# Layer 2's attention product computed transposed, and its feed-forward layer in three fp32r terms, in a graph attention kernel on eight cores

## The edit

- `O` is computed transposed: for each graph two products with the projected features as the stationary side and the turned probabilities as the moving one. `oT` and its copies fall away, and the ELU writes straight into `ot`.
- For the three two-graph units, `Ma`, `Mb` and `Y` are taken in three fp32r products of high and low parts. This adds the splitting of w1 and w2 (`fh`, `fl`), of the ELU's output (`oh`, `ol`) and of the ReLU's output (`rh`, `rl`) on ScalarE, VectorE and GpSimd.
- `Yi`, which turns `out + b2` back and puts it into PSUM, is now done for all five units, as two products of 128 columns for each graph; VectorE's sum (`Yb`) falls away, and the first layer norm steps read PSUM.
- The idle products are 12 at the start and 2 and 1 later, and the orders of all four engines are new. b2 is loaded as a column.

```diff
-ADDED_BY_PE = 3
+SPLIT_UNITS = 3
 BY_PE = 2
 FIRST_HEADS = (2, 3, 0, 1)
-WARM = (10,)
+WARM = (12, 2, 1)
 
 
 PE_ORDER = """
-    warm0@0 hT0@1 ab0@2 ab1@3 ab2@4 ab3@5 Q2@6 Q3 hT1@7 Q0@0 Q4@1 Q6@2 Q1 Q5 F0@7 F1@3 hT2@4 S0@5 F2@7 hT3@3 S1@4
-    S2@5 S3@7 F3@3 hT4@4 Q7 PT0@5 S4@7 F4@3 S5@4 PT1@5 S6@0 S7@6 PT2@7 W0@3 W1@1 PT3@5 W2@4 W3@2 PT4@7 G4@5 PT5@0
-    G5@3 G6@1 G7@7 G8@0 G9@5 G10@3 G11@1 W4@7 W5@6 W6@4 W7@0 Na0@2 Na1@7 Nb0 Nb1 W8@6 R0@5 W9@3 W10@1 W11@4 PT6@2
-    Na2@7 PT7@5 Nb2 Na3@0 P2_0@6 G12@3 G13@2 G14@5 O0@1 G15@6 Nb3 Na4@3 R1@2 Na5@7 W12@4 W13@5 W14@6 oT0@2 Nb4 W15@1
-    Nb5 P2_1@0 Na6@4 R2@5 O1@6 Ma0@0 Na7@3 Nb6 P2_2@2 Nb7 oT1@5 R3@1 Mb0@7 R4@6 O2@0 Y0@4 P2_3@2 Mb1@1 P2_4@5 oT2@7
-    O3@6 O4@3 Ma1@0 Ma2@2 Mb2@4 Y1@5 oT3@7 Y2@1 oT4@0 Ma3@6 Mb3@3 Mb4@4 Yi3@2 Yi4@7 Ma4@5 Y3 Y4
+    warm0@0 ab0@0 hT0@1 warm1@2 ab1@2 ab2@3 Q2@4 Q3 warm2@5 ab3@5 hT1@6 Q0@7 Q1 Q4@1 Q6@0 Q7 F0@2 F1@6 hT2@3 S0@7 F2@4
+    S1@5 Q5 hT3@2 S2@3 S3@6 F3@7 hT4@5 PT0@4 S4@2 S5@3 PT1@7 F4@6 W0@5 W1@1 W2@4 PT2@7 S6@0 PT3@6 W3@5 S7@7 G4@6 G5@2
+    G6@1 G7@3 Na0@4 Na1@0 Nb0 Nb1 W4@5 PT4@6 R0@2 W5@1 PT5@3 W6@7 PT6@4 W7@5 G8@6 G9@3 G10@2 PT7@1 G11@0 Na2@7 G12@4
+    G13@1 Na3@6 G14@3 W8@2 W9@0 P2_0@4 W10@1 G15@5 Nb2 Nb3 W11@2 O0@3 W12@4 R1@0 W13@5 W14@1 Na4@0 Na5@7 W15@2 P2_1@4
+    Nb4 Nb5 O1@5 Ma0@3 Mb0@4 R2@6 Na6@1 Na7@2 Nb6 P2_2@0 Nb7 R3@6 O2@7 R4@3 Ma1@5 Mb1@4 Yi0@0 P2_3@6 Yi1@1 Y0 O3@4
+    Ma2@7 P2_4@5 Mb2@3 Y1 O4@2 Yi2@6 Y2 Mb3@5 Ma3@4 Yi3@7 Yi4@3 Ma4@0 Mb4@2 Y3 Y4
 """.split()
 ACT_ORDER = """
-    aH0 hTe0 hTe1 whH0 whH1 whH2 whH3 LNr2 Fh0 Fh1 hTe2 LNr3 Su0 woH2 Fh2 hTe3 Se0 Su1 Su2 Su3 Fh3 Se1 Se2 Fh4 Su4
-    Se3 Su5 Se4 Se5 Wn0 Su6 We0 We1 PTe4 PTe5 Gh4 Gh5 Gh6 Wh0 Gh7 Wn2 Gh9 We2 Su7 Hh4 Wn3 Wn4 We3 We4 Wh1 We5 Wn6
-    Gh10 Se6 Wh4 Wn7 We6 We7 Se7 Ru0 We8 We9 Re0 PTe6 Wn10 Wn11 PTe7 We10 We11 Wh9 P2e0 Gh12 Gh13 On0 Nh2 Gh14 Ru1
-    Oe0 Wh11 We12 We13 Re1 We14 Wh13 Wh14 P2e1 Wn15 We15 Ru2 Wh15 Re2 On1 Oe1 Nh6 Ru3 Mbe0 Ru4 Re3 Re4 Oe2 Nh7 oTe2
-    On3 Oe3 Yn0 Oe4 oTe3 oTe4 Mae3 Mbe3 Mbe4 Yn1 Mae4
+    aH0 hTe0 hTe1 whH0 whH1 Qe0 Qe1 whH2 whH3 LNr2 Fh0 Fh1 Hh2 LNr3 Su0 Fh2 woH0 Su1 Se0 Se1 Fh3 Su2 Su3 hTe4 PTe0 Se2
+    Fh4 Se3 We0 Wn1 PTe2 We1 PTe3 We2 Su4 woH3 Su5 Wn3 We3 Gh4 Su6 Gh5 Wh3 Se4 Gh7 Se5 Su7 Hh4 Se6 Nh0 Se7 We4 Wn5
+    PTe5 Wh4 We5 Ru0 We6 PTe6 Gh8 PTe7 Gh9 Wn7 Re0 We7 Gh11 Wh6 Gh13 Wh7 We8 Wn10 Gh15 We9 Wh8 We10 Wh9 Wn11 We11 We12
+    Ru1 Nh2 Oe0 fh1 Re1 Wh10 We13 Wh12 oh0 Wn14 P2e1 Nh3 Wn15 We14 Wh13 We15 Wh15 Oe1 Ru2 Nh5 Mae0 Re2 oh1 Mbe0 Ru3
+    rh0 Nh6 Re3 Oe2 Mbe1 Mae1 Ru4 Nh7 P2e3 Re4 rh1 On3 Oe3 P2e4 Mae2 Mbe2 Yn0 On4 Oe4 Yn1 Mbe3 Mae3 Mae4 Mbe4
 """.split()
 DVE_ORDER = """
-    LNs0 LNr0 aL0 LNs1 wa0 wa1 LNr1 wa2 wa3 wa4 wa5 LNs2 wa6 wa7 LNb2 waS0 LNs3 MK0 Fl0 Fl1 LNb3 LNs4 woH0 woH1 Sm0
-    LNb4 Fl2 LNr4 Hh2 woH3 Sr0 Hh3 Sm1 Sm2 Fl3 hTe4 Sm3 Sr1 PTe0 Qe0 Qe1 Fl4 Sr2 Qe2 PTe1 Sm4 Sr3 Sm5 Qe3 PTe2 PTl2
-    Sr4 PTe3 Sr5 PTl3 Wn1 Wv0 Wv1 PTl4 PTl5 Gl4 Gl5 Gl6 Gl7 xb0 Gh8 Wv2 woL3 Gl8 Gh11 Wv3 Wh2 Wn5 Sm6 Wv4 Wv5 xb1
-    Wh3 Sm7 Wl3 Gl9 Wh5 Gl10 Gl11 Wv6 Sr6 Nd0 Nd1 Sr7 Nh0 Nh1 Wn8 Wv7 Sp7 Wl5 Rm0 Wn9 Wh6 Wh7 Wl6 Wl7 Wv8 Wv9 Wh8
-    PTl6 PTl7 Rr0 Wv10 Rp0 Wl8 Wl9 xb2 xb3 Wh10 Gl12 Gl13 Nd2 Wv11 Gh15 Nd3 Gl14 Gl15 Ov0 Wl11 Nh3 Rm1 Wn12 Wn13
-    Wv12 Wv13 Rr1 Wn14 Wh12 Rp1 Wl12 Wl13 Wv14 Nd4 Nd5 Nh4 oTe0 Wl14 Wv15 Nh5 Rm2 Wl15 Rr2 Rp2 Ov1 ob1 Mae0 Nd6 Nd7
-    P2e2 oTe1 Rm3 Rm4 On2 Rr3 Rr4 Rp3 Rp4 Ov2 P2e3 Yb0 P2e4 Yst0 On4 Mbe1 Ynb0 Mae1 ob2 Ov3 Ov4 Mbe2 Mae2 Yb1 Yst1
-    Yb2 ob4 Ynb1 Yst2 Yc2 Yst3 Yst4 Yc3 Yc4 Ye2 Ye3 Ye4
+    LNs0 aL0 LNr0 LNs1 wa0 wa1 LNr1 wa2 wa3 wa4 wa5 LNs2 wa6 wa7 LNb2 waS0 LNs3 MK0 Fl0 LNb3 hTe2 Fl1 LNs4 Sm0 LNb4
+    Fl2 Sm1 hTe3 Sr0 LNr4 woH1 Hh3 Fl3 Sr1 Sm2 Qe2 Sm3 PTe1 woH2 Qe3 Sr2 Wn0 Fl4 Sr3 Wv0 Wn2 PTl2 PTl3 Wv1 Wh0 Wv2 Wh1
+    Wh2 Sm4 Wl1 Wv3 Gl4 Sm5 Gh6 Sm6 Gl5 Gl6 Gl7 Sr4 Nd0 Sr5 Nd1 Sm7 Sr6 PTe4 Wn4 Sr7 Wv4 fh0 PTl4 PTl5 Wn6 Wv5 Nh1 Rm0
+    Wh5 Wv6 PTl6 PTl7 Gh10 Gl8 Gl9 Rr0 Gl10 Gh12 Gl11 Gl12 Rp0 Gl13 xb2 Wn8 Wv7 Wl6 Gh14 Wv8 Gl14 P2e0 Wn9 Wv9 Nd2 Nd3
+    Gl15 Wv10 Wn12 On0 Rm1 Wv11 Wh11 Wn13 Rr1 Wv12 Wv13 Rp1 Wl11 Ov0 fl0 Nd4 xb3 Wv14 On1 Nd5 Wv15 Nh4 Wh14 Rm2 Ov1
+    Rr2 Rp2 P2e2 Nd6 Nd7 Rm3 On2 rl0 Rr3 Rp3 Ov2 oh2 Rm4 Rr4 Rp4 Yst0 Ov3 ob3 Ynb0 rh2 rl2 Yst1 Ov4 ob4 Ynb1 Yst2 Yc2
+    Ye2 Yst3 Yc3 Yst4 Ye3 Yc4 Ye4
 """.split()
 POOL_ORDER = """
-    LNp0 LNp1 whL0 whL1 LNp2 LNp3 LNp4 Sp0 Hl2 Sp1 woL0 Sp2 whL2 Sp3 woL1 Sp4 Sp5 whL3 Hl3 woL2 Wl0 Wl1 Wl2 Wl4 Sp6
-    Hl4 Wl10 xb4 ob0 Yp0 ob3 Yg0 Yo0 Yp1 Yp2 Yg1 Yo1 Yp3 Yp4
+    LNp0 LNp1 whL0 LNp2 LNp3 LNp4 Hl2 Sp0 woL0 Sp1 whL1 woL1 Sp2 Sp3 whL2 woL2 xb0 Wl0 woL3 Wl2 Wl3 Hl3 whL3 Sp4 Sp5
+    Hl4 Sp6 Wl4 Sp7 Wl5 Wl7 Wl8 xb1 Wl9 Wl10 Wl12 ol0 Wl13 fl1 Wl14 Wl15 xb4 ol1 ob0 ob1 ol2 rl1 Yp0 ob2 Yg0 Yp1 Yo0
+    Yp2 Yg1 Yo1 Yp3 Yp4
 """.split()
...
-        b2_bc, gamma_bc, beta_bc = (sb(f"{t}_bc", [P, O2]) for t in ("b2", "gamma", "beta"))
+        b2_col = sb("b2_col", [P, KO])
+        gamma_bc, beta_bc = (sb(f"{t}_bc", [P, O2]) for t in ("gamma", "beta"))
...
+        w2_h, w2_l = as_matrix(pick_f1[:]), as_matrix(pick_f2[:])
+
         def flat(ap):
             return ap.rearrange("p a c -> p (a c)")
 
@@ -185,9 +192,6 @@
 
         def x_by_chunk(b):
...
+        def split_ffn(n):
+            return ((w1_f[:], w1_h, w1_l), (w2_f[:], w2_h, w2_l))[n]
+
+        def split_o(u):
+            first, count = UNITS2[u]
+            return graphs(ot, UNITS2[u]), h_h[:, first:first + count, :], h_l[:, first:first + count, :]
+
+        def split_relu(u):
+            half, place = divmod(u, GP)
+            return tuple(t.rearrange("p (b c) -> p b c", b=GP) for t in (
+                graphs(ht, UNITS2[u]).rearrange("p b k c -> p (b k c)"), pt_h[:, half, place, :], pt_l[:, half, place, :]))
...
         def o_bias_parts(u):
-            return y_of(UNITS2[u]), o_f(UNITS2[u]), b2_bc[:].unsqueeze(1).to_broadcast([P, UNITS2[u][1], O2])
+            count = UNITS2[u][1]
+            return (y_of(UNITS2[u]).rearrange("o b (k n) -> o b k n", k=KO),
+                    graphs(ot, UNITS2[u]).rearrange("o b (k n) -> o b k n", k=KO),
+                    b2_col[:].unsqueeze(1).unsqueeze(3).to_broadcast([P, count, KO, P]))
...
+        def wait_ffn(eng, _):
+            eng.wait_ge(ffn_loaded, 32)
+            eng.wait_ge(s_mm, B)
+
+        def wait_relu(eng, u):
+            wait_step(eng, ma_relu, f"Mae{u}")
+            wait_step(eng, mb_relu, f"Mbe{u}")
...
+                elif stage == "Yi" and n >= ALONE:
+                    pe.wait_ge(y_centred, sum(UNITS2[n]) - UNITS2[ALONE][0])
                 elif stage == "Yi":
-                    pe.wait_ge(y_centred, sum(UNITS2[n]) - UNITS2[ALONE][0])
+                    pe.wait_ge(y_norm, sum(UNITS2[n]))
                 elif stage == "R":
...
                 psum = free_bank(f"O{u}")
                 for b in range(UNITS2[u][1]):
                     wait_step(pe, n_copied, f"Nh{UNITS2[u][0] + b}")
-                    mm = pe.matmul(psum[:, b * O2:(b + 1) * O2], in_turn(p2, UNITS2[u])[:, b, :], in_turn(wh2, UNITS2[u])[:, b, :],
-                                   start=True, stop=True)
-                mm.then_inc(o_mm, 1)
-
-            def turn_o(u):
-                pe.wait_ge(o_elu, u + 1)
-                psum = free_bank(f"oT{u}")
-                for b in range(UNITS2[u][1]):
                     for k in range(KO):
                         at = (b * KO + k) * P
-                        mm = pe.transpose(psum[:, at:at + P], o_f(UNITS2[u])[:, b, k * P:(k + 1) * P], ident[:])
-                mm.then_inc(ot_mm, 1)
+                        mm = pe.matmul(psum[:, at:at + P], in_turn(wh2, UNITS2[u])[:, b, k * P:(k + 1) * P],
+                                       in_turn(p2, UNITS2[u])[:, b, :], start=True, stop=True)
+                mm.then_inc(o_mm, 1)
 
             def mlp_in(u, d):
-                wait_step(pe, ot_copied, f"oTe{u}")
-                if u == 0:
-                    pe.wait_ge(ffn_loaded, 32)
                 cols = slice(d * P, (d + 1) * P)
+                if u < SPLIT_UNITS:
+                    wait_step(pe, o_low, f"ol{u}")
+                    wait_step(pe, ffn_low, "fl0")
+                    _, o_h, o_l = split_o(u)
+                    three(by_graph(free_bank(f"M{'ab'[d]}{u}"), u, P),
+                          [(w1_h[:, k, cols], w1_l[:, k, cols], o_h[:, :, k * P:(k + 1) * P], o_l[:, :, k * P:(k + 1) * P])
+                           for k in range(KO)]).then_inc((ma_mm, mb_mm)[d], 1)
+                    return
+                pe.wait_ge(o_elu, u + 1)
                 whole(by_graph(free_bank(f"M{'ab'[d]}{u}"), u, P),
                       [(w1_f[:, k, cols], graphs(ot, UNITS2[u])[:, :, k * P:(k + 1) * P]) for k in range(KO)]
                       ).then_inc((ma_mm, mb_mm)[d], 1)
@@ -640,19 +665,32 @@
                 wait_step(pe, o_bias, f"ob{u}")
                 psum = free_bank(f"Yi{u}")
                 for b in range(UNITS2[u][1]):
```

(128 more changed lines are left out.)

35 lines of the change are left out of this document (15 added, 20 removed).

## What the kernel has to compute

```python
def _gat_heads(x, adj, W, a):            # x: [B,N,F], W: [H,F,O], a: [H,2O] -> [B,H,N,O]
    Wh = jnp.einsum('bnf,hfo->bhno', x, W)
    f1 = jnp.einsum('bhno,ho->bhn', Wh, a[:, :O])
    f2 = jnp.einsum('bhno,ho->bhn', Wh, a[:, O:])
    e = f1[:, :, :, None] + f2[:, :, None, :]
    e = jnp.where(e > 0, e, 0.01 * e)
    e = jnp.where(adj[None, None] > 0, e, -1e9)
    return jnp.einsum('bhnm,bhmo->bhno', softmax(e), Wh)

h = relu(layernorm(x))                               # x: [64,128,256] float32
h = elu(_gat_heads(h, adj, W_heads, a_heads))        # 4 heads of 256
h = transpose(h, (0, 2, 1, 3)).reshape(B, N, -1)     # [B,128,1024]
out = elu(_gat_heads(h, adj, W_out[None], a_out[None])[:, 0])   # 256 wide
y = relu(out @ w1 + b1) @ w2 + b2 + out              # w1, w2: 256 x 256
return x + layernorm(y) * ln_gamma + ln_beta
```

## Where the time went without the edit

| | |
|---|---|
| time before, median of 2 runs | 116.28 us (115.69 to 116.88) |
| profiled execution, its time | 116.3 us |
| its span (slowest core, core 7) | 113.6 us; the eight cores 112.1 to 113.6 us |
| busy in the span | TensorE 105.2 us (93%), VectorE 100.0 us (88%), ScalarE 68.3 us (60%), GpSimd 42.7 us (38%) |
| chain of work that ended last | TensorE 80%, VectorE 10%, DMA 4%, ScalarE 3% |
| mean granted TensorE clock | 0.970 on core 7, 0.980 to 0.994 on the others |

### Profiler output for the unedited kernel

One profiled execution on the slowest core, in us unless ns is written; L12 is line 12 of the kernel. 1 busy time (PEld: TensorE's weight loads), 2 busy tenths in 40 slices (PEclk: granted clock), 3 DMA queues, 4 the chain that ended last, 5 costly groups with the idle time before them and its releaser, 6 DMA issues.

```text
span 113.6 us, 2171 instructions; the slowest of 8 cores (112.1 to 113.6 us)
## 1 busy us (share of the span) xinstructions
PE 105.2 (93%) x697; PEld 93.8 (83%) x697; DVE 100.0 (88%) x287; ACT 68.3 (60%) x188; POOL 42.7 (38%) x47
## 2 busy tenths in 40 slices
PE   5879999999999999999999999999999999999900
PEld 2357878887998899999999989999999988889700
DVE  5499959999999999999999999579997979979691
ACT  3400848999999997794479552546477174714400
POOL 3110644088999903558000071230000000294880
PEclk9985999999999999999999999999999999999995
DMA  3999949500000000000000000000000000002025
GB/s 70 182 265 339 326 102 200 83 0 3 0 0 0 0 6 0 0 0 0 6 3 0 0 0 6 0 0 0 0 6 3 0 0 0 3 0 92 0 91 186
DMA packets 5406, 5.60 MB, mean 49 GB/s; under 512 B 644, under 2 KB 4740, under 8 KB 5396
## 3 DMA queue, kind: packets, MB, share of 16 engines
q1 hardware_dynamic: 5376, 5.44, 18.1%
q10 hardware_dynamic: 20, 0.03, 0.3%
HBM read 4.42 MB, written 1.05 MB: 48 GB/s over the span
## 4 chain that ended last, share of the span: by engine, by line
PE 80%; DVE 10%; DMA 4%; ACT 3%; issue 1%; DVEq 0%
PE bank L470 14%; PE bank L464 8%; PE bank L462 8%; PE bank L463 8%; PE bank L586 7%; PE bank L587 7%; PE bank L588 7%; PE bank L654 6%; DMA pt_f<-in_a_heads_row_dram 4%; PE bank L556 3%; PE bank L617 3%; PE bank L537 2%; PE bank L600 2%; DVE z_shift L892 2%; PE bank L627 2%; DVE ot L877 1%
## 5 line engine op out<-in xcount | busy, mean ns | idle before, releaser
L1100 POOL TENSOR_TENSOR rstd<-ve,half_power 128x2 f32<-128x2 f32 (+1 forms) x10 | 6.9, 693 | 32.2 <-DVE ve L818 32.2
L586 PE MATMUL bank<-wout_h,h_h 128*128 128x256 f32 x64 | 18.8, 293 | 0.0
L588 PE MATMUL bank<-wout_h,h_l 128*128 128x256 f32 x64 | 18.1, 282 | 0.0
L587 PE MATMUL bank<-wout_l,h_h 128*128 128x256 f32 x64 | 18.1, 282 | 0.0
L1134 POOL TENSOR_TENSOR h_l<-elu_out,h_h 128x512 fp32r<-128x512 f32 x5 | 6.6, 1328 | 18.9 <-DVE h_h L1056 12.1
L462 PE MATMUL bank<-g_h,wheads_h 128*128 128x256 f32 x48 | 13.7, 285 | 0.0
L464 PE MATMUL bank<-g_h,wheads_l 128*128 128x256 f32 x48 | 13.6, 283 | 0.0
L463 PE MATMUL bank<-g_l,wheads_h 128*128 128x256 f32 x48 | 13.6, 283 | 0.0
L726 ACT ACTIVATE elu_exp<-elu_exp 128x512 f32<-128x512 f32 x16 | 9.7, 628 | 6.2 <-DVE elu_exp L926 6.1
L701 ACT ACTIVATE z<-z,z_shift 128x128 f32<-128x128 f32 x32 | 12.4, 404 | 0.0
L587 PEld LDWEIGHTS bank<-wout_l,h_h 128*128 128x128 f32 x64 | 12.2, 191 | 0.1
(11 more groups left out here) (136 smaller groups left out, 293.3 us busy)
## 6 DMA issues: line engine op xcount, KB each, us to landing
z<-in_L_gnn_W_heads_dram SPq DMA_DIRECT2D x4, 256.0 KB, 5.8
elu_out<-in_L_gnn_W_out_dram SPq DMA_DIRECT2D x2, 512.0 KB, 8.5
x_in<-in_x_dram SPq DMA_DIRECT2D x3, 256.0 KB, 6.6
out_dram<-z SPq DMA_DIRECT2D x3, 256.0 KB, 2.2
w_f<-in_L_gnn_w_dram SPq DMA_DIRECT2D x2, 256.0 KB, 10.4
x_in<-in_x_dram SPq DMA_DIRECT2D x2, 128.0 KB, 2.9
ao_all<-in_L_gnn_a_out_dram SPq DMA_DIRECT2D x1, 256.0 KB, 11.8
out_dram<-z SPq DMA_DIRECT2D x2, 128.0 KB, 2.1
```

Of the source, the lines that this page charges most:

```text
L586: pe.matmul(psum, h1_h[:, p % 2, head, o, cols], wo_h[:, k, :], start=(k == 0), stop=False)
L587: pe.matmul(psum, h1_h[:, p % 2, head, o, cols], wo_l[:, k, :], start=False, stop=False)
L588: mm = pe.matmul(psum, h1_l[:, p % 2, head, o, cols], wo_h[:, k, :], start=False, stop=(k == KH - 1))
```

## Forecast, written ahead of the run

TensorE was taken as the bound from 30 us to its last product, with a VectorE tail behind. TensorE minus 0.6, tail about 1 saved, start 0.5 saved: minus 2.1 us, 114.2 us (112.2 to 116.6).

## On the chip

The kernel now needs 4.8% more time.

The changed kernel takes 121.16 us (median of 11 runs), the kernel before 116.87 us beside it: ratio 1.0478, 95% interval 1.0414 to 1.0542. It is slower by 4.8%, on all eight cores (spans 117.7 to 118.7 us, where they were 112.1 to 113.6 us). The ratio leaves out executions in which a lower clock slowed some of the cores, so it is not the quotient of the two medians, which is 1.037.

The account below looks back on a forecast made before the run.

Parts of the forecast that it names:

- The sum of prices on TensorE for the changed stages, minus 0.6 us: TensorE's added product times, turns dropped, idle products up to 0.7 us included: minus 0.2 to minus 0.9 us, likeliest minus 0.6.
- the longer chain of splits: ELU to ReLU with high and low parts: TensorE waits about 1 us in four end units, giving 118.2 us.
- The new orders win or lose 1 us in the first 30 us: First 30 us, where three engines are tied together: the new orders may win or lose another 1 us.
- VectorE loses three sums and two copies, and gains splits of about the same cost: VectorE's work: three sums and two copies fall away, splits of about the same cost come in.
- The tail saves about 1 us: Behind TensorE's last product: scalings and one centring moved ahead of the last moments should save about 1 us.
- The start saves 0.5 us: First eight fp32 records, slowed by low clock, lost 1.7 us; two more idle products should bring back 0.5 us.

## Looking back

### Why the prediction was wrong

The forecast was 114.2 us (112.2 to 116.6 us); it took 121.16 us.

**The main cause.** The new orders set GpSimd's elementwise work on SBUF at the times at which VectorE has its own operations on SBUF, and VectorE has to wait for GpSimd's to end. Between 17 and 46 us nine of its operations were held so and took 6.45 us longer than alone (a 0.42 us cast took up to 1.51 us, a 128x2 operation 1.22 us in place of 0.16 us). VectorE sets the pace there, so TensorE waited 4.1 us for VectorE in two places, and 0.3 us for GpSimd in a third, where it had not waited before. Three measurements show it. With the same changed computation in the old orders the kernel took 116.47 us, the same as before (116.11 us). With twelve of GpSimd's subtractions cut to one column, and only zeros written ahead of them, it took 116.07 us, where the same zeros with the full subtractions took 123.30 us. And the kernel of before, given eleven GpSimd subtractions whose result nobody reads, went from 116.11 to 120.28 us.

The sizes agree. From TensorE's first product with `rows` for the scores of the third graph to its last product of all, the kernel before took 86.8 us, or 85.9 us without a block product of 0.86 us that the new order has ahead of that place. The changed kernel took 90.1 us (on the five cores whose clock stayed up), and 85.9 us again with the subtractions cut short. So GpSimd's work cost 4.2 us there, about as much as the new waits.

**A smaller part has another cause.** In the kernel before, core 7 lost time at the start to a low clock, which hides that the changed kernel is also slower there: the scores of the third graph came at 19.2 us before and at 21.0 us changed (middle of the eight), 1.8 us later, of which the block product is 0.9 us. With the subtractions cut short it still came at 20.9 us. So about 1 us of the loss on most cores lies in the start and is not GpSimd's holding of VectorE; which of the new orders or the five more idle products it comes from is not shown.

The Trainium skill, page "SBUF — State Buffer", section "Who interferes with whom", says that VectorE and GpSimd share one pair of SBUF ports, that a VectorE cast or one-tensor operation on SBUF that runs in a two-port mode, or one with two SBUF inputs beside a GpSimd instruction that reads SBUF, contends with GpSimd, and that the one that comes first keeps the pair "for the whole instruction". The traces agree: casts, the `h_f` operations, the two-input subtraction and the two-input 128x2 operation were held, while the reductions (0.67 us at 38.46 and 41.55 us) and the ELU from PSUM (0.68 us at 35.37 us) kept their lengths.

**Step by step.**

- *The sum of prices on TensorE for the changed stages, minus 0.6 us: close.* The prices held: 0.12 us for an fp32r product, 0.22 us for an fp32 one of 128 columns. Counted over the same work (all that stands behind the projection's end, and the attention and feed-forward products of layer 2 that stand ahead of it) TensorE took 20.6 us instead of 20.9 us, with 0.3 us of a new wait in it. That is minus 0.5 us without the wait, where minus 0.9 us was forecast for this work and up to 0.7 us was added for the idle products. The fear that the longer chain of splits leaves TensorE waiting at the end was rightly held small: there was that one wait of 0.3 us.
- *The new orders win or lose 1 us in the first 30 us: this step failed.* It saw three engines tied together, set plus or minus 1 us on it, and entered it in the sum as nothing, without a reason. TensorE lost 4.4 us in new waits, 2.0 us of it by 31 us and 2.4 us at 38 us, and about 1 us more at the start on most cores. What an order moves is also which two engines work on SBUF at once: GpSimd's list had grown from 39 to 57 steps, and it could have been laid against VectorE's, step against step. GpSimd's busy time rose from 42.7 to 63.9 us.
- *VectorE loses three sums and two copies, and gains splits of about the same cost: right in count, wrong in time.* It had 25 instructions fewer and 0.9 us more of busy time, since the same forms took longer.
- *The tail saves about 1 us: failed.* From TensorE's last product to the end it took 6.7 us in the middle of the eight cores, and 6.6 us before (on core 7, the slowest, 6.85 and 5.8 us). The two scalings that were moved forward met GpSimd's multiplication and addition for the unit before and took up to 1.48 us instead of 0.48 us. Putting the old order back shortened VectorE's part from 4.51 to 3.25 us behind TensorE, but the end then came 3.7 us behind VectorE instead of 2.3 us, where four results come together for the stores, and the time, 120.9 us, can't be told from 121.16 us. The forecast counted VectorE's steps and not the stores behind them.
- *The start saves 0.5 us: on core 7 alone, and no time came of it.* The first eight fp32 records took 1.92 us instead of 3.44 us, at full granted clock, and the scores of the third graph began 0.78 us earlier (20.25 instead of 21.03 us) with one block product more done. But only core 7 had the low clock at the start (granted 0.90 from 0 to 17 us); the other seven had 1.00 and nothing to win back, and came to that place 1.1 to 2.6 us later.

The clock explains little. On three of the eight cores it fell to its half level, 1.2 GHz, from 41.7 to 44.9 us, behind TensorE's 2.4 us wait (products 0.21 us apart instead of 0.12 us on core 7). It did cost those three 1.5 us: from the scores of the third graph to TensorE's last product they took 91.6 us, the other five 90.1 us. But they had come to that place up to 1.4 us earlier, so their spans, 118.6 to 118.7 us, are hardly longer than the longest of the other five, 118.5 us.

What stays open: how the loss divides between the single GpSimd steps, what the 1 us at the start is, and whether the idle products inside TensorE's list cost or gain anything; none of these was tried alone.

### What to carry to other kernels

Before trusting a sum of durations, lay VectorE's and GpSimd's lists side by side: in this kernel a VectorE cast, scaling or two-input operation on SBUF that met one of GpSimd's took what was left of GpSimd's operation (with the memsets, also of those that followed without a gap) and nearly its own time on top: the `h_l` subtraction came 0.83 us before GpSimd's end and took 1.37 us, 0.68 us alone. GpSimd work of 1.4 us a piece that nobody waits for cost about 0.38 us each (4.17 us for eleven), so moving work to GpSimd is not free even when GpSimd is half idle. When a large change mixes a new computation with new orders, ask first whether the stage in which the orders matter has an engine without slack; here that was VectorE, busy 28.7 of the 29 us from 17 to 46 us before the change.

### What was not expected of the hardware

- A VectorE operation can be held for much longer than one GpSimd instruction: with five memsets of 0.52 to 1.80 us back to back, an operation of 0.40 us took 4.39 us and ended after the last of them.
- A short VectorE operation is held as long as a long one: one on 128x2 elements, 0.16 us alone, took 1.22 us beside a 1.27 us subtraction on GpSimd. In the tail two more of that size took 1.00 and 1.21 us. With the old orders they were held too (0.93 and 1.22 us added in the chain of waits), and that kernel was no slower than before.
- Such a hold stands in the trace as busy time of VectorE, not as waiting: its busy share from 17 to 46 us was 27.3 us of 29 while it started 50 instructions instead of 66. Only the duration of one form against its own minimum shows it.
